# A bidirectional Mamba layer with experts on one Trainium2 core: a third working bank, SBUF operations behind odd scans, GpSimd's product with C one group at a time

## The chip, the cores and the metric

The kernel runs on one core of a Trainium2 chip. The metric is the device time of one execution in microseconds. Five engines matter: TensorE (PE; its weight loads are PEld), VectorE (DVE), ScalarE (ACT), GpSimd (POOL), and SyncE (SP), which issues the DMAs.

## The reference

The input x is 8 rows of 1024 steps of 128 values, float32. In short:

```
x = x + layernorm(mamba_pair(layernorm(x)))     # both directions of time
x = x + layernorm(experts(layernorm(x)))        # 8 experts, the 2 best per token

mamba, per direction (Di=256 channels, N=16 states, R=64):
  xz = layer_norm(x) @ W_in + b_in;  xp, z = split(xz)
  xp = silu(causal 4-tap convolution of xp)
  dt, B, C = split(xp @ W_xproj)
  delta = softplus(dt @ W_dt + b_dt)
  h[t] = exp(delta[t] * A) * h[t-1] + delta[t] * B[t] * xp[t]     # per channel and state
  y[t] = sum over states of C[t] * h[t], + xp[t] * D;  y = y * silu(z)
  out = x + y @ W_out + b_out
gate = sigmoid([fwd, bwd] @ Wg + bg);  value = [fwd, bwd] @ Wv + bv
result = (gate * value + (1 - gate) * fwd + (1 - gate) * bwd) / 2
```

## The kernel before, in words

The program has two phases, `mamba` and `experts`. The change is in `mamba` alone; `experts` starts when the last row of the first phase is stored.

`mamba` works on 8 rows one after the other. A row has 4 units: two directions by two halves of 512 steps (units 0, 1 forward, 2, 3 backward; units 1 and 3 go on from the state, the carry, which units 0 and 2 leave). A unit has 32 groups of 128 pairs of channel and state (32 channels by 4 states; 8 groups of 32 channels share four states, which is a round). So a row is 128 slots, and each slot has one scan: one instruction of DVE over 128 partitions and 512 steps (L887). Everything else is fitted around the scans:

- ScalarE makes the decay `da` = exp(delta * A) for each group (`decay`, L668), two slots ahead, into a ring of 4. It also makes three quarters of `uB` = delta * xp * B with time on the partitions (`times_b`, L655), and DVE the last quarter (L871). TensorE turns `uB` back to channels on the partitions into `bb` in PSUM (`turn_back`, L1082), two slots ahead, into a ring of 4 banks.
- The scan reads `da` (SBUF) and `bb` (PSUM), and writes `hs` (SBUF), a ring of 8 groups.
- GpSimd multiplies `hs` by C (`two_groups`, L471) for two groups in one instruction of 1024 columns, after each odd scan. In units 0 and 2 it first copies the last column of both (`carry`, L467).
- TensorE sums over states (`reduce`, L1099): 4 groups at a time into two banks Y, LAG + 3 slots behind. A scan waits for the sum of the groups 8 before it, since it overwrites them (`reduced`).
- DVE multiplies Y by silu(z) (`gate_y`, L896), TensorE applies W_out (`product_out`), and ScalarE takes the result to `fbT` (`take_out`, L676).

For each unit to come the front part runs meanwhile: x products with the four taps (`product_x`), the bias (`conv`), tanh and silu (`silu_x`, L843), the product with W_xproj (`product_dbl`, L1045), B turned (`turn_b`), the product with W_dt (`product_delta`), a softplus out of Abs, Relu, Exp and Ln with a correction by GpSimd (L444) and DVE (`softplus_sum` L855, `make_delta` L860), z (`product_z`, L1039; `silu_z`, L849), u = delta * xp by GpSimd (L453), and its turning (`turn_u`). All of this uses two banks of PSUM, W, one per half of the channels; the turning of x, `turn_b`, `product_out`, the gate and value products of the finished row and the turning of its sum use the same two banks.

PSUM has 8 banks: 4 for `bb`, 2 for Y, 2 for W.

The order on each engine is written out by hand. Each engine has a function `step` for a slot s of row b; `unit(rel)` gives the unit whose first slot is `rel` slots before s (a negative `rel` means ahead of that unit), `whole(rel)` the same for a row. Engines meet only by semaphores, and each engine's queue is strictly in order. Slots FIRST to -1 come ahead of row 0, LAST slots follow the last row. On DVE a slot begins with its scan, so an operation placed at `unit(r)` runs directly behind the scan of that slot: `unit(-36)` is slot 28 of the unit before.

## Time and profile before

| | us |
|---|---|
| median of three runs | 2789.18 (2783.96 to 2791.08) |
| the profiled execution | 2794.86 |
| its span, first to last instruction | 2793.1 |
| mean granted TensorE clock | 0.861 |
| busy: DVE / ACT / PE / POOL | 2213.1 / 2071.8 / 2040.5 / 1876.1 |
| first scan starts | 73.5 |
| last store of the first phase is issued | 2206.2 |

The span is the time from the first to the last instruction of the profiled execution; some 1.8 us of that execution's time lie outside it. Busy time counts instructions, not what they wait for inside: an instruction that has been started and is held up by another engine counts as busy. A wait that is listed for one instruction is the idle time of its engine just before it. The rows on which the argument rests stand below, behind the change.

### The profile page before, as it was taken

Reading aid. Unit: us, or ns where it says so; the run is one execution under the profiler, and the core shown is the slowest. Engines: PE = TensorE matmul, PEld = TensorE weight load, DVE = VectorE, ACT = ScalarE, POOL = GpSimd, SP = SyncE. Lnnn points to the kernel's source line nnn. Section 1 sums busy time; section 2 is a strip of 40 time slices with the busy share of each in tenths; the row PEclk is TensorE's granted clock in tenths of the full one; section 3 lists DMA queues with packets and bytes.
Section 4 is the critical chain, followed back from the end, with each engine's and each line's share of the span. In section 5 each row is a group of like instructions: output and inputs, shape, how many; then the busy total and the mean of one; then the engine's idle time right before and its main releaser. Section 6 shows DMA issues by size and latency. Waiting matters only on the chain. (4 is left out here: it accounts for less than half of the span.)

```text
span 2793.1 us, 41175 instructions
## 1 busy us (share of the span) xinstructions
PE 2040.5 (73%) x10777; PEld 1215.8 (44%) x10777; DVE 2213.1 (79%) x3360; ACT 2071.8 (74%) x4136; POOL 1876.1 (67%) x1436
## 2 busy tenths in 40 slices
PE   4777787778777877887787778777877524999930
PEld 2433443344344433443344444343444323999920
DVE  3888898989898989898988898888899554555753
ACT  4988898889888988888798889888987111566621
POOL 1677677767776776777677767766777355654776
PEclk8888999888998998899889989988897655999965
DMA  7322222222222222232222222222222335777832
GB/s 247 79 59 54 54 65 62 54 62 69 62 57 63 62 61 65 64 75 66 65 65 62 54 62 62 64 54 61 58 66 56 94 119 187 245 250 238 272 97 64
DMA packets 157573, 256.74 MB, mean 92 GB/s; under 512 B 24348, under 2 KB 66520, under 8 KB 157016
## 3 DMA queue, kind: packets, MB, share of 16 engines
q1 hardware_dynamic: 148888, 225.11, 29.1%
q0 software_dynamic: 8192, 16.79, 2.1%
q10 hardware_dynamic: 256, 12.06, 1.3%
q8 instruction: 101, 1.65, 0.3%
q14 instruction: 136, 1.11, 0.1%
HBM read 199.33 MB, written 66.60 MB: 95 GB/s over the span
## 5 line engine op out<-in xcount | busy, mean ns | idle before, releaser
L471 POOL TENSOR_TENSOR hs<-hs,Crep 128x1024 f32<-128x1024 f32 x512 | 1216.3, 2379 | 240.4 <-DVE hs L887 214.6
L1082 PEld LDWEIGHTS bb<-ident,uB 128*128 128x128 f32 x4096 | 521.5, 154 | 675.1 <-issue 379.6
L668 ACT ACTIVATE da<-Drep,negA 128x512 f32<-128x512 f32 x1024 | 731.4, 714 | 108.2 <-DVE hs L887 101.6
L1082 PE MATMUL bb<-ident,uB 128*128 128x128 f32 x4096 | 694.7, 303 | 109.5 <-DVE hs L887 97.2
L887 DVE TENSOR_TENSOR_SCAN hs<-da,bb 128x512 f32<-128x512 f32 x512 | 610.0, 1207 | 134.2 <-PE Y L1099 90.9
L887 DVE TENSOR_TENSOR_SCAN hs<-da,carry,bb 128x512 f32<-128x512 f32 x512 | 641.2, 1267 | 83.4 <-PE Y L1099 65.7
L655 ACT ACTIVATE uB<-uT,BT 128x256 f32<-128x256 f32 x1536 | 688.1, 497 | 0.0
L871 DVE TENSOR_SCALAR uB<-uT,BT 128x256 f32<-128x256 f32 x512 | 356.5, 697 | 3.1 <-ACT uT L645 3.1
L1099 PE MATMUL Y<-hs,red 128*32 128x512 f32 x2048 | 309.3, 660 | 12.2 <-POOL hs L471 11.8
L1027 PE MATMUL W<-x2T,Wk 128*128 128x512 f32 x512 | 259.2, 612 | 5.7 <-DVE Wk L828 5.0
L1039 PE MATMUL W<-x2T,Wz 128*128 128x512 f32 x128 | 98.2, 861 | 173.9 <-ACT fbT L676 173.9
L444 POOL TENSOR_TENSOR w1p<-ex,w1p 128x512 f32<-128x512 f32 x64 | 95.8, 1497 | 183.5 <-ACT w1p L633 183.5
L1898 PEld LDWEIGHTS Ob<-wbuf,hT 128*128 128x128 f32 x1472 | 192.0, 191 | 16.1 <-ACT hT L1576 0.2
L1898 PE MATMUL Ob<-wbuf,hT 128*128 128x128 f32 x1472 | 193.4, 274 | 0.0
L467 POOL COPY carry<-hs 128x2 f32<-128x2 f32 x256 | 47.6, 186 | 208.2 <-DVE hs L887 208.1
L1888 PE MATMUL Hb<-xhi,w1s 128*128 128x512 f32 x368 | 160.8, 438 | 0.0
L1478 POOL DMA_INDIRECT xg_scratch<-xln,slot x128 | 128.5, 1004 | 43.4 <-issue 36.0
L1045 PE MATMUL W<-xp,Wdbc 128*96 128x512 f32 x128 | 90.7, 799 | 90.5 <-DVE xp L843 90.5
L1504 POOL DMA_INDIRECT ya<-yg_scratch,slot x128 | 128.9, 1007 | 36.9 <-issue 36.9
L1570 ACT ACTIVATE xhi<-Tx 128x512 fp32r<-128x512 f32 x46 | 27.5, 599 | 125.6 <-PE Tx L1874 122.8
L1757 DVE TENSOR_TENSOR Ob<-Ob,wbuf 128x512 f32<-128x512 f32 x46 | 32.1, 698 | 108.8 <-PE Ob L1898 108.8
L1576 ACT ACTIVATE hT<-Hb,wbuf 128x512 f32<-128x512 f32 x184 | 116.3, 683 | 0.0
(192 smaller groups left out, 2876.1 us busy)
## 6 DMA issues: line engine op xcount, KB each, us to landing
Drep<-delta_scratch SPq DMA_DIRECT2D x256, 256.0 KB, 4.6
Crep<-c_scratch SPq DMA_DIRECT2D x512, 64.0 KB, 2.1
w1s<-w1tab_scratch SPq DMA_DIRECT2D x46, 512.0 KB, 4.0
wbuf<-wtab_scratch SPq DMA_DIRECT2D x46, 450.0 KB, 4.7
delta_scratch<-lg SPq DMA_DIRECT2D x64, 256.0 KB, 2.0
xtile<-xg_scratch SPq DMA_DIRECT2D x46, 256.0 KB, 3.0
yg_scratch<-ytile SPq DMA_DIRECT2D x46, 256.0 KB, 2.3
xn<-in_L_attn_x SPq DMA_DIRECT2D x8, 512.0 KB, 6.9
```

The lines of the kernel that those rows point to most:

```text
L471: nc.gpsimd.tensor_tensor(h, h, Crep[:, r:r + 1, :].to_broadcast([P, 2, CH]), ALU.mult) \
L655: nc.scalar.activation(uB[:, r % 2, t, :, 32 * n:32 * n + 32], uT[:, u % 2, t, :].rearrange("p (g c) -> p g c", c=32), ACT.Copy, scale=BT[ ...
L668: nc.scalar.activation(da[:, s % DEEP, :], Drep[:, k, :], ACT.Exp, scale=negA[:, at:at + 1]) \
L871: nc.vector.tensor_scalar(uB[:, r % 2, t, :, 32 * n:32 * n + 32], uT[:, u % 2, t, :].rearrange("p (g c) -> p g c", c=32), BT[:, u % 2, t, ...
L887: nc.vector.tensor_tensor_scan(directed(hs[:, s % HRING, :], d), directed(da[:, s % DEEP, :], d), directed(bb[:, s % DEEP, :], d), initial ...
L1027: product = nc.tensor.matmul(W[:, half, :], Wk[:, d, k, P * half:P * half + P], x2T[:, at:at + CH], start=(k == 0), stop=(k == TAPS - 1))
L1082: last = nc.tensor.transpose(bb[:, s % DEEP, P * t:P * t + P], uB[:, r % 2, t, k, :], ident[:, :])
L1099: last = nc.tensor.matmul(Y[32 * q:32 * q + 32, half, :], red[:, :], hs[:, s % HRING, :], start=False, stop=(r == ROUNDS - 1), skip_group_ ...
L1478: nc.gpsimd.indirect_dma_start(out=xg[b], out_offset=bass.IndirectOffsetOnAxis(slot[:, b, k, t:t + 1], 0), in_=xln[:, b, t, :], in_offset= ...
L1504: nc.gpsimd.indirect_dma_start(out=ya[:, c % NF, k, j, :], out_offset=None, in_=yg[b], in_offset=bass.IndirectOffsetOnAxis(slot[:, b, k, t ...
L1888: last = nc.tensor.matmul(Hb[:, n % HB, :], w, xx[:, g % 2, :], start=(m == 0), stop=(m == 2))
L1898: last = nc.tensor.matmul(Ob[:, q, j, :], hT[:, n % HB, P * j:P * j + P], wbuf[:, k, E_W2 + DM * f:E_W2 + DM * f + DM], start=(f == 0 and ...
```

## The change

- PSUM: `bb` has 3 banks instead of 4. The fourth is a third working bank, V. It takes the turning of x (now in two halves), `turn_b`, `product_out`, the gate product and then the value product (one after the other), and the turning of the sum (two halves). W is left to x, dbl, delta, z and u. The waits on these are changed to match. The sum of a row goes to a tensor of its own in SBUF, `ts`, instead of `tok`.
- `b_buffer` gives the bank of each slot: three in turn, with one shift at slot 41 since 128 is not a multiple of 3.
- GpSimd: `one_group` takes the place of `two_groups`: one product of 512 columns and, in units 0 and 2, one copy of one column, for each scan. `hc_ready` counts every group.
- LAG is 3 instead of 4: `reduce` comes one slot earlier, and now at the head of TensorE's step, ahead of `turn_back`.
- The order is written anew on every engine. On DVE the operations with SBUF operands alone stand behind odd slots: `times_b` goes from one instruction behind each of slots 0 to 3 (mod 8) to two behind slots 7 and 1; `make_delta` from slots 13, 14 to 13, 15; the normalising of the sum and `make_x3` to odd slots. `silu_x` goes from slots 30, 33 to 28, 30, `product_dbl` from 32, 34 to 31, 33, `turn_b` from 28 to 27 ahead. The end of a row (gate, sum, normalising, store) comes 4 to 29 slots earlier.

The diff, cut to its core:

```diff
-LAG = 4
+LAG = 3
...
+SHIFT = GROUPS + 9
+B_BUFFER = [(s + SLOTS) % 3 if s < SHIFT else s % 3 for s in range(SLOTS)]
+
+
+def b_buffer(s):
+
+    own = B_BUFFER[s]
+    return own, max(e for e in range(s - 6, s) if B_BUFFER[e % SLOTS] == own)
...
-FIRST, LAST = -72, 124
+FIRST, LAST = -72, 102
...
+    ts = sb("ts", [P, TILES, DM])
...
-    bb = pb("bb", [P, DEEP, CH])
+    bb = pb("bb", [P, 3, CH])
+    V = pb("V", [P, CH])
...
-    carry_saved = sig("carry_saved", GROUPS)
-    hc_ready = sig("hc_ready", SLOTS // 2)
+    carry_saved = sig("carry_saved", 2 * GROUPS)
+    hc_ready = sig("hc_ready", SLOTS)
...
-        def two_groups(b, s):
+        def one_group(b, s):
 
             u, g = divmod(s, GROUPS)
             direction, _ = unit_of(u)
-            h = hs[:, s % HRING:s % HRING + 2, :]
+            h = hs[:, s % HRING, :]
             r = g // RSLOTS
-            pool.wait_ge(h_ready.sem, h_ready.at(b, s + 2))
+            pool.wait_ge(h_ready.sem, h_ready.at(b, s + 1))
             if u % 2 == 0:
                 pool.sem_inc(pool_ticks.sem, 1)
                 last = CH - 1 if direction == 0 else 0
                 at = direction * GROUPS + g
-                nc.gpsimd.tensor_copy(carry[:, at:at + 2], h[:, :, last]).then_inc(carry_saved.sem, 1)
-                pool.wait_ge(carry_saved.sem, carry_saved.at(b, at // 2 + 1))
+                nc.gpsimd.tensor_copy(carry[:, at:at + 1], h[:, last:last + 1]).then_inc(carry_saved.sem, 1)
+                pool.wait_ge(carry_saved.sem, carry_saved.at(b, at + 1))
             if g % RSLOTS == 0:
                 pool.wait_ge(crep_loaded[r].sem, crep_loaded[r].at(b, 64 * (u + 1)))
-            nc.gpsimd.tensor_tensor(h, h, Crep[:, r:r + 1, :].to_broadcast([P, 2, CH]), ALU.mult) \
-                .then_inc(hc_ready.sem, 1)
+            nc.gpsimd.tensor_tensor(h, h, Crep[:, r, :], ALU.mult).then_inc(hc_ready.sem, 1)
...
-        def evacuate_x2(b):
-            act.wait_ge(x2_turned.sem, x2_turned.at(b, 1))
+        def evacuate_x2(b, c):
+            act.wait_ge(x2_turned.sem, x2_turned.at(b, c + 1))
             act.wait_ge(z_mm.sem, z_mm.at(b, 0))
-            nc.scalar.activation(x2T[:, PAD:PAD + STEPS], W[:, :, :].rearrange("p a t -> p (a t)"),
-                                 ACT.Copy).then_inc(x2T_ready.sem, 1)
+            nc.scalar.activation(x2T[:, PAD + CH * c:PAD + CH * c + CH], V[:, :], ACT.Copy).then_inc(x2T_ready.sem, 1)
...
-            if at := unit(-37):
-                conv(*at, 0)
-            if at := unit(-35):
-                tanh_x(*at, 0)
-            if at := unit(-34):
-                conv(*at, 1)
-            if at := unit(-32):
-                tanh_x(*at, 1)
-            if at := unit(-29):
+            for half in range(NH):
+                if at := unit(-40 + 2 * half):
+                    conv(*at, half)
+                if at := unit(-38 + 2 * half):
+                    tanh_x(*at, half)
+            if at := unit(-30):
                 take_dbl(*at)
-            if at := unit(-27):
+            if at := unit(-26):
                 take_bt(*at)
-                absolute(*at, 0)
-            if at := unit(-26):
-                rectified(*at, 0)
-            if at := unit(-25):
-                absolute(*at, 1)
-                rectified(*at, 1)
+            for half in range(NH):
+                if at := unit(-26 + half):
+                    absolute(*at, half)
+                    rectified(*at, half)
...
+                if at := unit(-21 + half):
+                    gate_z(*at, half)
+                if at := unit(-14 + 2 * half):
+                    take_u(*at, half)
+            if at := unit(44):
                 take_out(*at)
-            if at := unit(-21):
...
             for r in range(ROUNDS):
-                for i in range(4):
-                    if at := unit(RSLOTS * r - 8 + i):
-                        for k in range(TD * i, TD * (i + 1)):
+                for i in range(2):
+                    if at := unit(RSLOTS * r - 9 + 2 * i):
+                        for k in range(2 * TD * i, 2 * TD * (i + 1)):
                             times_b(*at, r, k)
             for half in range(NH):
-                if at := unit(-36 + 3 * half):
+                if at := unit(-39 + 2 * half):
                     if at[1] % 2 == 0:
                         fix_edge(*at, half)
-                if at := unit(-34 + 3 * half):
+                if at := unit(-36 + 2 * half):
...
                     silu_x(*at, half)
-                if at := unit(33 + 4 * half):
+                if at := unit(32 + 4 * half):
                     gate_y(*at, half)
-                if at := unit(-19 + half):
+                if at := unit(-19 + 2 * half):
                     make_delta(*at, half)
             if at := unit(-21):
                 softplus_sum(*at)
-            if at := unit(-17):
+            if at := unit(-16):
...
-        def turn(src, signal):
-            for t in range(TILES):
-                last = nc.tensor.transpose(W[:, t // 4, P * (t % 4):P * (t % 4) + P], src[:, t, :], ident[:, :])
+        def turn(src, c, signal):
+            for t in range(TILES // 2):
+                last = nc.tensor.transpose(V[:, P * t:P * t + P], src[:, TILES // 2 * c + t, :], ident[:, :])
             last.then_inc(signal.sem, 1)
 
-        def turn_x2(b):
-            pe.wait_ge(ut_ready.sem, ut_ready.at(b, 0))
-            pe.wait_ge(x2_ready.sem, x2_ready.at(b, TILES))
-            turn(tok, x2_turned)
+        def turn_x2(b, c):
+            pe.wait_ge(x2_ready.sem, x2_ready.at(b, TILES // 2 * (c + 1)))
+            if c == 0:
+                pe.wait_ge(fb_ready.sem, fb_ready.at(b, -2))
+            else:
+                pe.wait_ge(x2T_ready.sem, x2T_ready.at(b, c))
+            turn(tok, c, x2_turned)
...
         def turn_b(b, u):
             pe.wait_ge(dbl_ready.sem, dbl_ready.at(b, u + 1))
+            if u == 0:
+                pe.wait_ge(x2T_ready.sem, x2T_ready.at(b, NCH))
+            elif u == 1:
+                pe.wait_ge(fb_ready.sem, fb_ready.at(b, u - 2))
+            elif u == 2:
+                pe.wait_ge(a4_ready.sem, a4_ready.at(b - 1, 1))
+            else:
+                pe.wait_ge(sum_copied.sem, sum_copied.at(b - 1, NCH))
             for t in range(4):
-                last = nc.tensor.matmul(W[:, 1, NS * t:NS * t + NS], dbl[:, P * t:P * t + P],
+                last = nc.tensor.matmul(V[:, NS * t:NS * t + NS], dbl[:, P * t:P * t + P],
...
-            pe.wait_ge(h_ready.sem, h_ready.at(b, s - DEEP + 1))
+            own, before = b_buffer(s)
+            pe.wait_ge(h_ready.sem, h_ready.at(b, before + 1))
             for t in range(4):
-                last = nc.tensor.transpose(bb[:, s % DEEP, P * t:P * t + P], uB[:, r % 2, t, k, :], ident[:, :])
+                last = nc.tensor.transpose(bb[:, own, P * t:P * t + P], uB[:, r % 2, t, k, :], ident[:, :])
...
-                if q % 2 == 0:
-                    pe.wait_ge(hc_ready.sem, hc_ready.at(b, s // 2 + 1))
+                pe.wait_ge(hc_ready.sem, hc_ready.at(b, s + 1))
...
-        def products_gated(b, c, k, after):
-            if k == 0:
+        def products_gated(b, c, k, inside):
+            if k == 1:
+                pe.wait_ge(tg_ready.sem, tg_ready.at(b, c + 1))
+            elif c == 0:
                 pe.wait_ge(fb_ready.sem, fb_ready.at(b, UNITS))
-            if after:
-                pe.wait_ge(ut_ready.sem, ut_ready.at(b + 1, NH * (c + 1) + k + 1))
-            elif c:
-                pe.wait_ge(tg_ready.sem, tg_ready.at(b, c))
+            elif inside:
+                pe.wait_ge(fb_ready.sem, fb_ready.at(b, UNITS + 1))
+            else:
                 pe.wait_ge(a4_ready.sem, a4_ready.at(b, c))
             cut = slice(CH * c, CH * c + CH)
             weights, signal = ((Wgs, gate_mm), (Wvs, value_mm))[k]
             for d in range(2):
-                last = nc.tensor.matmul(W[:, k, :], weights[:, d, :], fbT[:, d, cut], start=(d == 0), stop=(d == 1))
+                last = nc.tensor.matmul(V[:, :], weights[:, d, :], fbT[:, d, cut], start=(d == 0), stop=(d == 1))
...
+            for m in range(RSLOTS):
+                if at := unit(LAG + 3 + 4 * m):
+                    reduce(at[0], RSLOTS * at[1] + m)
...
+                for i in range(2):
+                    if at := unit(-42 + 2 * half + i):
+                        product_x(*at, half, 2 * i)
+                        product_x(*at, half, 2 * i + 1)
+                if at := unit(-33 + 2 * half):
+                    product_dbl(*at, half)
+                if at := unit(-27 + half):
+                    product_delta(*at, half)
+            if at := unit(-27):
+                turn_b(*at)
+            for part in range(NH + 1):
+                if at := unit(41 + part):
...
+                if at := unit(-22 + half):
+                    product_z(*at, half)
+                if at := unit(-15 + 2 * half):
                     turn_u(*at, half)
             for c in range(NCH):
                 for k in range(2):
-                    if (row := whole(148 + GROUPS * c + k)) is not None:
+                    if (row := whole(143 + GROUPS * c + 4 * k)) is not None:
                         products_gated(row, c, k, inside)
-            if (row := whole(-44)) is not None:
-                turn_x2(row)
-            if (row := whole(214)) is not None:
-                turn_sum(row, inside, after)
+                if (row := whole(-49 + 4 * c)) is not None:
+                    turn_x2(row, c)
+                if (row := whole(185 + 4 * c)) is not None:
+                    turn_sum(row, c)
```

The functions `stats_gated`, `normalise_sum`, `make_x3` and `take_sum` are the same but for `ts` in place of `tok`; in `step`, only slot numbers change elsewhere.

## Rows read from the trace of the kernel before

**Rows 1.** the page's first part: busy us, share of the span, instructions of each engine
```profile
PE 2040.5 (73%) x10777; PEld 1215.8 (44%) x10777; DVE 2213.1 (79%) x3360; ACT 2071.8 (74%) x4136; POOL 1876.1 (67%) x1436
```

**Rows 2.** stretches of 727 to 994 us, opening of four units: busy us per engine
```profile
sum 44.29, PE 30.09 PEld 14.52 DVE 32.46 ACT 33.42 POOL 29.73; mean PE 7.52 PEld 3.63 DVE 8.11 ACT 8.35 POOL 7.43
```

**Rows 3.** the same, middle of the four units
```profile
sum 107.02, PE 81.23 PEld 44.72 DVE 92.63 ACT 98.62 POOL 68.14; mean PE 20.31 PEld 11.18 DVE 23.16 ACT 24.66 POOL 17.04
```

**Rows 4.** the same, last part of the four units
```profile
sum 115.00, PE 96.20 PEld 50.05 DVE 109.78 ACT 98.19 POOL 91.90; mean PE 24.05 PEld 12.51 DVE 27.45 ACT 24.55 POOL 22.97
```

**Rows 5.** groups by line, DVE, that row: count, busy us, mean ns, idle before
```profile
L887 DVE TENSOR_TENSOR_SCAN hs<-da,carry,bb 128x512 f32<-128x512 f32 x64 | 80.3, 1268 | 10.2 <-PE Y L1099 8.2 <-issue 2.0
L887 DVE TENSOR_TENSOR_SCAN hs<-da,bb 128x512 f32<-128x512 f32 x64 | 76.3, 1207 | 18.0 <-PE Y L1099 12.4 <-issue 4.5 <-PE bb L1082 1.1
L871 DVE TENSOR_SCALAR uB<-uT,BT 128x256 f32<-128x256 f32 x64 | 44.1, 689 | 0.0
L860 DVE TENSOR_TENSOR lg<-lg,w1p 128x512 f32<-128x512 f32 x8 | 14.7, 1839 | 0.0
```

**Rows 6.** waits of DVE, that row: us in total, times, longest
```profile
DVE hs L887 <- PE Y L1099: 20.6, 11, 3.3
DVE hs L887 <- issue: 6.5, 7, 2.1
...
DVE hs L887 <- PE bb L1082: 1.1, 2, 0.7
```

**Rows 7.** waits of TensorE, that row
```profile
PE W L1039 <- ACT fbT L676: 23.3, 4, 7.2
...
PE W L1045 <- DVE xp L843: 10.6, 3, 4.0
```

**Rows 8.** timeline at scan 4 of unit 1: start us, duration us
```profile
800.59 2.02 PE L1045 MATMUL W<-xp,Wdbc 128*96 128x512 f32 x2 [3.15 <-DVE xp L843]
...
805.10 1.50 PE L1099 MATMUL Y<-hs,red 128*32 128x512 f32 x8
...
806.68 1.28 DVE L887 TENSOR_TENSOR_SCAN hs<-da,carry,bb 128x512 f32<-128x512 f32 x1 [3.28 <-PE Y L1099]
```

**Rows 9.** timeline, DVE and GpSimd, 892 to 898 us
```profile
892.86 2.11 DVE L860 TENSOR_TENSOR lg<-lg,w1p 128x512 f32<-128x512 f32 x1
...
894.38 1.72 POOL L444 TENSOR_TENSOR w1p<-ex,w1p 128x512 f32<-128x512 f32 x1
...
896.04 0.18 POOL L467 COPY carry<-hs 128x2 f32<-128x2 f32 x1
...
896.26 0.67 DVE L860 TENSOR_TENSOR lg<-lg,w1p 128x512 f32<-128x512 f32 x1
896.30 2.86 POOL L471 TENSOR_TENSOR hs<-hs,Crep 128x1024 f32<-128x1024 f32 x1
```

**Rows 10.** timeline behind an odd scan, 576 us
```profile
576.32 0.33 DVE L871 TENSOR_SCALAR uB<-uT,BT 128x256 f32<-128x256 f32 x1
...
576.47 2.38 POOL L471 TENSOR_TENSOR hs<-hs,Crep 128x1024 f32<-128x1024 f32 x1 [1.42 <-DVE hs L887]
576.56 4.79 DVE L887 TENSOR_TENSOR_SCAN hs<-da,carry,bb 128x512 f32<-128x512 f32 x4
```

**Rows 11.** timeline of GpSimd after the last row's scans
```profile
2165.23 9.38 POOL L471 TENSOR_TENSOR hs<-hs,Crep 128x1024 f32<-128x1024 f32 x4 [0.95 <-DVE hs L887]
2183.08 1.26 POOL L479 TENSOR_TENSOR sfb<-fbT 128x512 f32<-128x512 f32 x1 [8.47 <-ACT fbT L676]
```

**Rows 12.** timeline, DVE and GpSimd, 1101 us
```profile
1101.37 0.37 DVE L871 TENSOR_SCALAR uB<-uT,BT 128x256 f32<-128x256 f32 x1
...
1101.56 1.31 POOL L453 TENSOR_TENSOR u<-lg,xp 128x512 f32<-128x512 f32 x1
1101.67 2.29 DVE L936 TENSOR_TENSOR x<-tok,x 128x1024 f32<-128x1024 f32 x1
```

**Rows 13.** timeline of ScalarE at the last row's gate
```profile
2185.08 0.69 ACT L683 ACTIVATE tg<-W,halfbg 128x512 f32<-128x512 f32 x1 [2.08 <-PE W L1137]
```

176 lines of the change are left out of this document (63 added, 113 removed).

## The prediction

> **What bounds the kernel now.** I read the page's busy shares first, then one row of the input in stretches, then who waits for whom, then single places of the timeline.
>
> The first part of the page [rows 1] shows no engine full: the Vector engine (DVE) has the largest share, 79% over the whole span. The span has two phases. The second (the experts, from about 2207 us) is not touched, so all that counts is the first: eight rows of 128 scans each. I cut one row (727 to 994 us) at the same scans of its four units of 32 (the first unit at 727.29, 738.65 and 767.50, the others alike) and read the sum lines; they add up to 44.29 + 107.02 + 115.00 = 266.3 us [rows 2 to 4], 2.08 us a scan. A scan takes 1207 ns, or 1267 with a carry [rows 5], and they overlap at their ends: four with a carry run in 4.79 us [rows 10], so one is issued every 1.20, without carry every 1.13.
>
> The stretches: opening, scans 0 to 3: 44.29/4 = 11.07 us a unit, and no engine is full: DVE 8.11, ScalarE 8.35, TensorE 7.52, GpSimd 7.43 [rows 2]. Middle, scans 4 to about 15: 26.76 us, ScalarE 24.66, DVE 23.16 [rows 3]: ScalarE, with two table loads and the softplus, nearly sets the pace. Last, the other 16 scans: 28.75 us, DVE 27.45, ScalarE 24.55 [rows 4]: DVE sets it. Together 66.6 a unit.
>
> DVE's own waits in that row come to 31 us, 20.6 of them before a scan that waits for the sums on TensorE (Y), 6.5 marked "issue", which stand among the ScalarE-heavy scans 13 and 14 [rows 6]. TensorE in turn waits 23.3 us for fbT to be evacuated from the bank that z needs and 10.6 us for xp before the dbl product [rows 7]. How one becomes the other is seen at scan 4 of a unit: TensorE idles 3.15 us until xp is there (800.59), so the sums start only at 805.10, and scan 4 starts at 806.68 after 3.28 us of idling [rows 8]. Such waits come 11 times in the row, at scan 4 and again at 8 or 9 and 0.
>
> The rest of DVE's loss is hidden inside its busy time. The TENSOR_SCALAR uB<-uT,BT takes 0.33 us alone [rows 10], but 689 ns on average; lg<-lg,w1p takes 0.67 alone [rows 9] and 1839 ns on average [rows 5]. That is 64 x 0.36 + 8 x 1.17 = 23 + 9.4, and with the normalising and x3 some 34 us a row (an estimate). The timeline shows why: the operation that begins at 892.86 while GpSimd works takes 2.11 us, and GpSimd's own operation that follows is in turn longer by 0.46 (1.72 against 1.26) [rows 9, 11]. 
>
> **The change part by part.**
>
> *1. Third working bank and the new order.* A bank V takes what used W by turns (x2 transposes, B, out, gate and value, sum). Gone are TensorE's wait of z for fbT and, by the moved steps, the wait for xp: silu_x now stands at slots 28 and 30, its products at 31 and 33, and before TensorE comes to the second of them it has a transpose behind it that waited for scan 32, so xp is there. The reduction goes ahead of the transposes and one slot earlier. What is late next in the opening is ScalarE, 8.35 us of work. I take 8.6 us instead of 11.07: -2.5 a unit, -9.9 a row; bounds 0 (the stall only moves) and -2.7 a unit (ScalarE's floor). In the middle ScalarE covers everything: 26.76 against 24.66 of work, from which I take -0.7 a unit, -2.8 a row; bounds 0 and -8.4. The last stretch has no idle time to give. The smaller parts (x2 and the sum in two halves, two more ScalarE copies a row) cost some 0.3 us of ScalarE, nothing here.
>
> *2. Three banks for the scan's input instead of four.* A transpose for scan s now waits for scan s-3, leaving two scans (2.3 us) of cover where there were three. A step of TensorE that holds a reduction, a transpose and two x products can outlast that. Waits for bb were two in the row, 1.1 us together, the longest 0.7 [rows 6]. I take three such waits more, 1.6 us a row; bounds 0 and +8 (0.7 at three steps of each unit). No row of before shows three banks.
>
> *3. GpSimd's product one group at a time.* Now 1024 columns back to back take 9.38/4 = 2.345 us; 512 columns take 1.26 alone [rows 11]. So 128 x 1.25 = 160 against 64 x 2.345 = 150: +10 us a row. The carry copy, in units 0 and 2 only, comes once per group: its product starts 0.26 us after it [rows 9], 32 more of them: +8.3. GpSimd goes from 29.73 + 68.14 + 91.90 = 190 us a row [rows 2 to 4] to about 208, under 260: it does not set the pace on average. What it gains is latency: the last product of a group of four is done 1.4 us after its scan instead of 2.5. That is inside part 1.
>
> The Trainium skill, page "GPSIMD Engine Reference", section 3.1, measures 4497 ns for 2048 columns; in proportion 512 would be 1.12 us, an estimate of that page by which the row would be 144 us instead of 150 and the split would be free of charge. The trace's 1.26 us for this size speaks against it; either way it is off the path.
>
> *4. SBUF operations behind odd scans.* uB<-uT,BT now comes as a pair behind scans 7 and 1 of every eight, 32 pairs a row; lg<-lg,w1p, softplus_sum, the normalising and x3 also go behind odd scans. Behind an odd scan GpSimd of before was idle, and DVE came first: at 576.32 the TENSOR_SCALAR took 0.33 while the product began at 576.47 [rows 10]. With one product per scan this is so after no scan. In units 1 and 3 (no copy): product s-1 starts 0.15 us after scan s and ends at 1.41, scan s gives way at 1.20, so the first of the pair waits 0.2; GpSimd's product s then asks before the second of the pair does and holds it for 1.24. The trace has exactly that order: TENSOR_SCALAR at 1101.37, GpSimd at 1101.56, and the next DVE operation, begun 1101.67, takes 2.29 us: it waits until GpSimd is done at 1102.87, 1.20 us [rows 12]. A pair so costs 0.2 + 1.24 = 1.43 to 1.44. In units 0 and 2 the product ends at 0.15 + 0.26 + 1.24 = 1.65, the scan gives way at 1.13: the first waits 0.5 and the second slips in between copy and product: 0.7. Per row 16 x 1.43 + 16 x 0.7 = 34, and 13 single operations and four normalising pairs by 0.2 to 0.7 each, 8: 42 against 34 now, +7.6. Where ScalarE sets the pace (three of eight pairs) it costs nothing: +4.8 on the path. Bounds: no blocking at all -20; a GpSimd that is behind, so that the first waits half a product more, +17.5.
>
> *5. Waits that are added.* The reduction stands at the head of TensorE's step and waits for GpSimd; the transposes of the later scans and all products queue behind it, and DVE after them. In units 0 and 2 GpSimd needs 1.5 us a group, scans 1.13, so this wait grows to the ring's limit in the last stretch and is then GpSimd's pace: 16 x 1.5, one u product (1.26) and some 3 us of DVE's turns are 28.3 us, under the 28.75 of now: 0, with +2 a row as upper bound. The value product waits for the tanh three slots earlier, the B transposes for a bank V emptied at least a slot before, ScalarE for x3 17 slots after it is made, and SP only issues the residual load and the store of x3 earlier in its queue: 0 each, covered by two slots of some 4 us.
>
> *Sum.* -9.9 - 2.8 + 1.6 + 4.8 = -6.3 us a row, eight rows: -50. Behind the last scan GpSimd ends 1 us earlier, but the value product now waits for the tanh (0.69 us [rows 13]) and its semaphore, twice, and the sum is turned in two halves: net +2. The profiled execution took 2794.9 us (span 2793.1 and 1.8 around it), so 2747; the median of the runs is 5.7 below it: **2741 us**. The likeliest case's own range is 2715 to 2775.
>
> **Rivals.**
>
> *A: the blocks do not reach the path.* If the ring of eight and ScalarE's lead absorb them (part 4 at 0), the opening goes to its floor (-10.8) and the middle gives 4: -14.8 a row, -118 + 2, so 2673. For it: ScalarE is 86% busy in the row and would then be the bound at 230 of 251. Against: in the last stretch DVE has no idle time, every block there was paid.
>
> *B: slower. GpSimd is always behind, and each pair pays twice.* Place: the last stretch of each unit. In units 0 and 2 a product with its copy takes 1.5 us, a scan 1.13; in 1 and 3 1.25 against 1.20. Once behind, a DVE operation arrives in the middle of a product. Part 4 at +17.5, all of it on the path, parts 1 and 2 as before: +6.4 a row, 2789 + 51 + 2 = 2842. It decides from about +11 a row on the path. For it: the copies, and all DVE blocks so far. Against: the ring lets DVE run only four or five scans ahead, and ScalarE's stretch lets GpSimd catch up in every unit.
>
> *C: no change.* The stalls of the opening reappear as waits for bb with three banks and for ScalarE (part 1 at a half, part 2 at +4): within 8 us of 2789.
>
> **Chances.** Forecast 0.45, A 0.19, B 0.26, C 0.10. A difference under 0.3% (8 us) can't be told from none. The forecast's range lies under 2781 but for its tail: faster 0.62; same 0.11; slower 0.27. The range that leaves out two in ten: 2655 to 2830.
>
> **What would show it.** Right: scan 4's wait for Y and TensorE's waits for fbT and xp gone; DVE idle a row down from 31 to about 16; uB<-uT,BT no shorter than 0.69 on average, with values near 1.5 for the second of a pair in odd units; products of 1.26 us, busy GpSimd near 208 a row; period 260. Wrong: uB<-uT,BT near 0.35 (A), or over 0.95 with GpSimd over 90% busy (B); waits for bb of over 5 us a row (part 2 mis-sized); waits for Y as now (C).

## The result and the profile after

The changed kernel takes 2782.73 us (median of 19 runs, 2773.72 to 2787.95), the kernel before 2789.73 on the same occasions (19 runs, 2783.55 to 2798.30). The ratio is 0.997, 95% interval 0.9961 to 0.998: faster by 7 us, where 48 were forecast. The profiled execution took 2774.91 us (span 2773.2).

The page's first part of the changed kernel, to be held against [rows 1]: DVE's busy time is the same to 2 us, GpSimd's is up by 125.

```profile
PE 2047.9 (74%) x10777; PEld 1176.6 (42%) x10777; DVE 2211.0 (80%) x3360; ACT 2080.5 (75%) x4152; POOL 2001.4 (72%) x2204
```

Four units in a row of the changed kernel (857.22 to 1122.4 us), cut at scans 4 and 16 as in [rows 2 to 4]: opening, middle, last part. For an exact comparison of the last two, the two rows behind them are of the kernel before with the cut at scan 16 to the scan (there it stood up to a scan earlier): middle and last part.

```profile
sum 27.88, PE 20.71 PEld 9.54 DVE 26.50 ACT 20.56 POOL 21.47; mean PE 5.18 PEld 2.39 DVE 6.63 ACT 5.14 POOL 5.37
...
sum 116.48, PE 86.54 PEld 44.88 DVE 96.28 ACT 110.11 POOL 87.70; mean PE 21.63 PEld 11.22 DVE 24.07 ACT 27.53 POOL 21.93
...
sum 120.84, PE 101.68 PEld 50.66 DVE 111.62 ACT 100.73 POOL 96.49; mean PE 25.42 PEld 12.67 DVE 27.91 ACT 25.18 POOL 24.12
```

```profile
sum 108.87, PE 81.53 PEld 44.81 DVE 94.49 ACT 100.47 POOL 69.87; mean PE 20.38 PEld 11.20 DVE 23.62 ACT 25.12 POOL 17.47
...
sum 113.14, PE 95.85 PEld 50.00 DVE 107.95 ACT 96.45 POOL 90.24; mean PE 23.96 PEld 12.50 DVE 26.99 ACT 24.11 POOL 22.56
```

The opening is down from 44.29 us to 27.88, further than forecast (34.4). The middle is up by 7.6 and the last part by 7.7, which gives nearly all of it back. In the middle ScalarE is now busy for 110.11 of 116.48 us.

Groups of one row (770 to 1035 us), DVE and GpSimd: count, busy us, mean ns, idle before. They answer to [rows 5, 11].

```profile
L887 DVE TENSOR_TENSOR_SCAN hs<-da,carry,bb 128x512 f32<-128x512 f32 x64 | 79.1, 1262 | 5.8 <-issue 5.3 <-PE bb L1082 0.4
L887 DVE TENSOR_TENSOR_SCAN hs<-da,bb 128x512 f32<-128x512 f32 x65 | 76.8, 1206 | 15.8 <-issue 8.4 <-PE bb L1082 7.3
L872 DVE TENSOR_SCALAR uB<-uT,BT 128x256 f32<-128x256 f32 x64 | 43.9, 725 | 0.0
L861 DVE TENSOR_TENSOR lg<-lg,w1p 128x512 f32<-128x512 f32 x8 | 10.2, 1279 | 0.0
...
L483 POOL TENSOR_TENSOR hs<-hs,Crep 128x512 f32<-128x512 f32 x129 | 165.9, 1295 | 29.4 <-DVE hs L887 23.9 <-POOL carry L479 0.3
L479 POOL COPY carry<-hs 128x1 f32<-128x1 f32 x64 | 15.2, 237 | 10.4 <-DVE hs L887 10.2
```

Waits of DVE and of TensorE in that row, against [rows 6, 7]: us in total, times, longest.

```profile
DVE hs L887 <- issue: 13.8, 10, 2.4
DVE hs L887 <- PE bb L1082: 7.8, 8, 3.0
DVE lg L856 <- ACT lg L651: 6.4, 4, 1.7
DVE W L837 <- ACT W L585: 2.3, 2, 1.5
...
PE bb L1082 <- DVE hs L887: 45.6, 35, 4.5
PE Y L1098 <- POOL hs L483: 4.0, 6, 1.2
```

No scan waits for Y any more, and TensorE's waits for fbT and xp are gone, as forecast. But DVE still idles 30.5 us in the row (31 before). What stands there now is bb (7.8 against 1.1) and ScalarE. "Issue" is ScalarE here: each of these 10 scans begins within 0.2 us of the end of its own `da` on ScalarE. The timeline of the same kernel around scans 11 to 13 shows two of them (start us, duration us, idle before in brackets):

```profile
875.21 1.06 ACT L634 ACTIVATE ex<-ex 128x1024 f32<-128x1024 f32 x1
...
876.18 0.70 ACT L679 ACTIVATE da<-Drep,negA 128x512 f32<-128x512 f32 x1
...
876.79 0.89 ACT L666 ACTIVATE uB<-uT,BT 128x256 f32<-128x256 f32 x2
876.97 1.22 DVE L887 TENSOR_TENSOR_SCAN hs<-da,bb 128x512 f32<-128x512 f32 x1 [1.80 <-issue]
...
877.59 1.13 ACT L639 ACTIVATE w1p<-ex,ones 128x1024 f32<-128x1024 f32 x1
...
878.63 1.14 ACT L651 ACTIVATE lg<-ex,ones 128x1024 f32<-128x1024 f32 x1
...
879.67 0.71 ACT L679 ACTIVATE da<-Drep,negA 128x512 f32<-128x512 f32 x1
879.88 1.22 DVE L856 TENSOR_TENSOR lg<-lg,rl 128x1024 f32<-128x1024 f32 x1 [1.69 <-ACT lg L651]
...
882.23 1.28 ACT L733 ACT_TABLE_LOAD   x1
...
883.52 0.72 ACT L679 ACTIVATE da<-Drep,negA 128x512 f32<-128x512 f32 x1
...
884.33 1.22 DVE L887 TENSOR_TENSOR_SCAN hs<-da,bb 128x512 f32<-128x512 f32 x1 [2.09 <-issue]
```

ScalarE has no gap. The scans at 876.97 and 884.33 begin 0.09 us behind the end of their `da` (876.18 + 0.70, 883.52 + 0.72), and `softplus_sum` at 879.88 begins 0.11 us behind the end of the Ln (878.63 + 1.14).

The pairs behave as the prediction said, at a somewhat lower price. In an odd unit (start us, duration us):

```profile
792.95 1.61 DVE L872 TENSOR_SCALAR uB<-uT,BT 128x256 f32<-128x256 f32 x2
793.11 1.31 POOL L483 TENSOR_TENSOR hs<-hs,Crep 128x512 f32<-128x512 f32 x1 [0.42 <-DVE hs L887]
```

1.61 us for two operations that take 0.59 together when nothing is in their way: the first runs, GpSimd's product comes in 0.16 us after it, and the second runs behind the product.

### The profile page after: what moved, and what is told of

Its sections match the earlier page's. It is cut to its first block and busy times, and to the rows that moved or that the text cites. A ratio compares the mean times of both kernels' runs of the same rounds, so it can differ in the third digit from the quotient of the medians.

```text
span 2773.2 us, 42982 instructions
## 1 busy us (share of the span) xinstructions
PE 2047.9 (74%) x10777; PEld 1176.6 (42%) x10777; DVE 2211.0 (80%) x3360; ACT 2080.5 (75%) x4152; POOL 2001.4 (72%) x2204
## 5 line engine op out<-in xcount | busy, mean ns | idle before, releaser
L483 POOL TENSOR_TENSOR hs<-hs,Crep 128x512 f32<-128x512 f32 x1024 | 1315.2, 1295 | 230.5 <-DVE hs L887 186.6
L1082 PE MATMUL bb<-ident,uB 128*128 128x128 f32 x4096 | 660.7, 292 | 401.1 <-DVE hs L887 377.4
L1082 PEld LDWEIGHTS bb<-ident,uB 128*128 128x128 f32 x4096 | 474.6, 147 | 911.0 <-DVE hs L887 621.9
L887 DVE TENSOR_TENSOR_SCAN hs<-da,carry,bb 128x512 f32<-128x512 f32 x512 | 631.1, 1262 | 45.6 <-issue 31.9
L1098 PE MATMUL Y<-hs,red 128*32 128x512 f32 x2048 | 392.6, 678 | 32.2 <-POOL hs L483 32.2
L1023 PE MATMUL W<-x2T,Wk 128*128 128x512 f32 x512 | 243.3, 599 | 5.3 <-DVE Wk L829 5.3
L456 POOL TENSOR_TENSOR w1p<-ex,w1p 128x512 f32<-128x512 f32 x64 | 81.3, 1271 | 188.3 <-ACT w1p L643 188.3
L1887 PEld LDWEIGHTS Ob<-wbuf,hT 128*128 128x128 f32 x1472 | 191.8, 191 | 17.1 <-issue 1.3
L1887 PE MATMUL Ob<-wbuf,hT 128*128 128x128 f32 x1472 | 193.6, 275 | 0.5 <-ACT hT L1565 0.5
L479 POOL COPY carry<-hs 128x1 f32<-128x1 f32 x512 | 120.2, 235 | 79.3 <-DVE hs L887 78.0
L1098 PEld LDWEIGHTS Y<-hs,red 128*32 128x32 f32 x2048 | 54.1, 113 | 204.1 <-POOL hs L483 153.5
L1023 PEld LDWEIGHTS W<-x2T,Wk 128*128 128x128 f32 x512 | 88.9, 193 | 71.9 <-issue 66.2
```

The source lines that it names most:

```text
L483: nc.gpsimd.tensor_tensor(h, h, Crep[:, r, :], ALU.mult).then_inc(hc_ready.sem, 1)
L887: nc.vector.tensor_tensor_scan(directed(hs[:, s % HRING, :], d), directed(da[:, s % DEEP, :], d), directed(bb[:, b_buffer(s)[0], :], d), i ...
L1023: product = nc.tensor.matmul(W[:, half, :], Wk[:, d, k, P * half:P * half + P], x2T[:, at:at + CH], start=(k == 0), stop=(k == TAPS - 1))
L1082: last = nc.tensor.transpose(bb[:, own, P * t:P * t + P], uB[:, r % 2, t, k, :], ident[:, :])
L1098: last = nc.tensor.matmul(Y[32 * q:32 * q + 32, half, :], red[:, :], hs[:, s % HRING, :], start=False, stop=(r == ROUNDS - 1), skip_group_ ...
L1887: last = nc.tensor.matmul(Ob[:, q, j, :], hT[:, n % HB, P * j:P * j + P], wbuf[:, k, E_W2 + DM * f:E_W2 + DM * f + DM], start=(f == 0 and ...
```

## The experiments

Each is named by what it changes; times are medians, with the ratio to the kernel before as run beside it on the same chip. Where two runs of different rounds are compared, the difference is that of their ratios times 2790. The diffs are cut to their main lines (what changes with them, semaphore counts above all, is left out), marked by "...". A stretch table over 16 units of each trace, made from the start of every scan (scans 257 to 768), holds them together:

```
us a unit                       opening  middle   last    sum   time   ratio
before                            11.09   27.22  28.19  66.50   2790   1
one group (e6)                     9.34   26.90  26.95  63.19   2688   0.962
 + three banks for bb (e9)         9.36   26.80  28.24  64.40   2738   0.981
 + V and the new order (e4)        7.73   28.35  28.76  64.84   2735   0.980
 + pairs = the changed kernel      6.83   29.10  30.19  66.13   2783   0.997
```

Each line of it adds one part of the change. So the parts, added in this order, are worth -106, +53, -2 and +47 us. They sum to -8 by construction, since each is a step from one line to the next. In another order the prices differ: one product per group instead of one per two is worth 106 us in the kernel before, 88 in the changed kernel (e2), and 123 in the changed kernel with single uB operations (e7 against e4).

**First round: what took the gain of the opening?** Theory S: ScalarE, in the middle. Theory G: the blocks between DVE and GpSimd.

*e1*, the changed kernel with ScalarE's two correction passes of the softplus cut to 8 of their 512 columns (the correction of the others is left out; the first pass is shown):

```diff
...
-            nc.scalar.activation(w1p[:, :, :], ex[:, :, :], ACT.Identity, bias=ones[:, 0:1])
+            nc.scalar.activation(w1p[:, :, 0:8], ex[:, :, 0:8], ACT.Identity, bias=ones[:, 0:1])
...
```

> The changed kernel, but the two ScalarE passes of the softplus correction (w1p = ex + 1, then w1p - 1) are made on 8 of 512 columns per half instead of all, so that part of delta is not computed; all waits stay. It takes some 1.7 us of ScalarE's work out of scans 8 to 16 of each unit. Theory S (ScalarE's cluster in the middle of a unit sets its pace, and the opening's gain was given back there): 32 units x 1.7 = 54 us less than the changed kernel, near 2730. Theory G (GpSimd's product in halves and the SBUF operations it blocks took the gain): within 8 us of 2783.

Measured: 2730.25 us, ratio 0.978 (0.9763 to 0.9796): -53 against the changed kernel. S holds, at the time that it named: the middle fell from 29.10 to 27.86 us a unit, which is 40 of the 53 us.

*e2*, the changed kernel with GpSimd's product for two groups at a time again; *e3*, with the product on half of the columns (the rest isn't multiplied by C); *e4*, with one uB operation behind each of slots 7, 0, 1, 2 of every eight instead of two behind 7 and 1:

```diff
# e2
...
-            nc.gpsimd.tensor_tensor(h, h, Crep[:, r, :], ALU.mult)
+            nc.gpsimd.tensor_tensor(h, h, Crep[:, r:r + 1, :].to_broadcast([P, 2, CH]), ALU.mult)
# e3
...
+            nc.gpsimd.tensor_tensor(h[:, 0:CH // 2], h[:, 0:CH // 2], Crep[:, r, 0:CH // 2], ALU.mult)
# e4
...
-                for i in range(2):
-                    if at := unit(RSLOTS * r - 9 + 2 * i):
-                        for k in range(2 * TD * i, 2 * TD * (i + 1)):
+                for i in range(4):
+                    if at := unit(RSLOTS * r - 9 + i):
+                        for k in range(TD * i, TD * (i + 1)):
```

> The changed kernel with GpSimd's product (and carry copy) made for two groups at a time again, everything else as changed. Theory S: ScalarE still sets the middle; only the last stretch can change, so within 15 us of 2783. Theory G: the split is what cost the gain, so at least 30 us less, near 2745, the time that was forecast without part 3.

> The changed kernel, but GpSimd multiplies only the first 256 of 512 columns of each group by C (the rest is summed without C). A product takes about 0.7 instead of 1.28 us. Theory G: GpSimd's load and the blocks behind it fall by nearly a half, so 60 to 120 us less than 2783. Theory S: only what the blocked operations cost outside the middle comes back, about 5 pairs a unit at 0.5 us: up to 50 us less, and the middle of a unit (scans 4 to 16) stays at its length.

> The changed kernel with DVE's four uB operations of a round behind slots 7, 0, 1, 2 (mod 8), one each, instead of two behind 7 and two behind 1. The forecast's pair rule (the second of a pair waits for a whole product in units 1 and 3): each single one waits about 0.2 to 0.5 us, uB<-uT,BT falls from 0.73 to some 0.6 us on average, and 2 us a row or 15 us in all come back. If the pair is not what costs: the same time within 8 us and the same mean.

Measured: e2 2870.98 us, ratio 1.0286 (1.0268 to 1.0303), 88 above the changed kernel, which neither theory had; e3 2672.88, ratio 0.9573 (0.9557 to 0.9589), -110, in the range of G (the middle, which S had unchanged, fell from 29.10 to 27.80 us a unit); e4 2735.36, ratio 0.9803 (0.9787 to 0.9819), -47, three times what was expected of it. One thing stands behind the three. A pair in an odd unit of e2, then of e3 (timelines, start us, duration us), beside that of the changed kernel above:

```profile
875.43 2.70 DVE L872 TENSOR_SCALAR uB<-uT,BT 128x256 f32<-128x256 f32 x2
875.59 2.39 POOL L483 TENSOR_TENSOR hs<-hs,Crep 128x1024 f32<-128x1024 f32 x1 [2.59 <-DVE hs L888]
```

```profile
644.40 1.06 DVE L872 TENSOR_SCALAR uB<-uT,BT 128x256 f32<-128x256 f32 x2
...
644.55 0.75 POOL L483 TENSOR_TENSOR hs<-hs,Crep 128x256 f32<-128x256 f32 x1 [0.44 <-DVE hs L887]
```

With products of 0.75, 1.31 and 2.39 us a pair takes 1.06, 1.61 and 2.70 (the medians over 64 pairs in odd units are 1.06, 1.70 and 2.69): the product plus some 0.30. The second operation pays for one whole product. That is the rule of the Trainium skill, page "SBUF — State Buffer", section "SBUF: two separate sides", that the lock of the shared ports is held for the whole instruction; these three rows agree with it.

**Second round: is that the kernel's or the order's?** *e5*, the kernel before with the uB operations in pairs behind slots 1 and 3; *e6*, the kernel before with the product and carry copy of one group; *e7*, the changed kernel with both undone (e2 and e4 together); *e8*, e4 and besides ScalarE's two correction passes made by one DVE operation:

```diff
# e5
...
-                for i in range(4):
-                    if at := unit(RSLOTS * r - 8 + i):
+                for i in range(2):
+                    if at := unit(RSLOTS * r - 7 + 2 * i):
# e6
...
-            nc.gpsimd.tensor_tensor(h, h, Crep[:, r:r + 1, :].to_broadcast([P, 2, CH]), ALU.mult)
+            nc.gpsimd.tensor_tensor(h, h, Crep[:, r, :], ALU.mult)
# e8, on DVE behind scan 9, in place of softplus_one and softplus_back on ScalarE
...
+            nc.vector.tensor_scalar(w1p[:, :, :], ex[:, :, :], 1.0, -1.0, ALU.add, ALU.add)
```

> The kernel before with DVE's uB operations two behind slots 1 and 3 of every eight instead of one behind each of slots 0 to 3; nothing else is changed. Theory P (the second operation of a pair waits for one whole product of GpSimd, here 1024 columns, 2.38 us): in units 1 and 3 a pair takes 2.7 us, in all the mean of one operation goes from 0.69 to 0.85-0.95 us, DVE's busy time up by 80 to 130 us, of which about half to nearly all reaches the end: 2830 to 2890. Rival R (the 47 us that un-pairing gave in the changed kernel belong to that kernel's own order, above all its three banks): within 20 us of 2790.

> The kernel before with GpSimd's product and carry copy for one group at a time; nothing else is changed. Theory P: with single uB operations each now meets a product of 1.26 us instead of 2.34, so their mean falls from 0.69 to about 0.5 us (-90 us of DVE's busy time), and lg<-lg,w1p from 1.84 to about 1.3 us (-35); half of that or more reaches the end: 2700 to 2760. GpSimd's own busy time goes up by about 18 us a row without effect. Rival R (the product's size costs nothing on the path, as the prediction put it): 2785 to 2795. Rival L (the longer GpSimd load sets the pace in units 0 and 2): slower than 2795.

> The changed kernel with both undone: product for two groups at a time, and one uB operation behind each of slots 7, 0, 1, 2 instead of two behind 7 and 1. What is left is the third working bank and the rest of the new order. Theory P: pairs were what made the two-group product so dear (2871); with single operations it costs about what it costs in the kernel before: the mean of a uB operation 0.65 to 0.75 us, time 2750 to 2790, and its distance to the kernel before is the whole worth of the third bank and the new order. Rival Q (the two-group product is dear because the reduction comes one slot earlier and waits for it, LAG 3): 2820 to 2850, with waits for hs or Y on TensorE.

> The changed kernel with one uB operation behind each of slots 7, 0, 1, 2, and ScalarE's two correction passes of the softplus (1 + ex, minus 1; 2 x 1024 columns a unit) made by one operation of DVE behind scan 9. Theory S (ScalarE's cluster around scans 9 to 15 holds DVE up, and DVE has room there): the two gains add in part: 2700 to 2725. Rival (DVE's own 1.2 us and the block that it meets, 32 times, cost as much as ScalarE's passes gave, up to 58 us): 2725 to 2745.

Measured: e5 2834.06, ratio 1.015 (1.0127 to 1.0173); e6 2688.18, ratio 0.9621 (0.9598 to 0.9643); e7 2858.77, ratio 1.0245 (1.0203 to 1.0288); e8 2675.24, ratio 0.957 (0.9544 to 0.9595).

e5 is at the low end of theory P: pairs cost 40 us in the old order too, with two-group products. (With such products in the new order, e2 against e7, they cost only 11 us: there the single operations too take 835 ns on average over the whole run, 699 in the kernel before.) e6 went beyond what P expected: of all parts of the change the one that was priced at nothing on the path brought 106 us by itself. Its groups over 600 to 1664 us:

```profile
L871 DVE TENSOR_SCALAR uB<-uT,BT 128x256 f32<-128x256 f32 x272 | 126.9, 467 | 0.0
L860 DVE TENSOR_TENSOR lg<-lg,w1p 128x512 f32<-128x512 f32 x32 | 33.6, 1051 | 0.0
```

Against 689 and 1839 ns in [rows 5]: a single operation that meets a product waits for the rest of 1.29 us, not of 2.38. DVE's busy time falls from 2213.1 to 2086.8 us in the page, by 126; 106 reach the end. DVE's idle time does not fall: over the 16 units it is 33.3 us a row, against 30.9 before. So the gain lies in the shorter blocks inside DVE's operations; earlier sums, or TensorE's granted clock, which is higher as well (0.92 against 0.89 over these units), would have shown in DVE's idle time.

e7 refutes P's 2750 to 2790 and lies above Q's 2820 to 2850 too. Q's mechanism shows only in part: between 600 and 1664 us TensorE's reduction waits 39.0 us for GpSimd's hs there (17.1 in the changed kernel). Together with e6 it says more: with two-group products the changed kernel's banks and order stand 68 us behind the kernel before, with one-group products (e4 against e6) 51. So the third working bank, with the bank that it takes from bb, and the new order were together not the gain but a loss. e8 went below its theory (2700 to 2725): DVE's one operation in place of ScalarE's two passes is worth 65 us against e4, and the rival, that DVE would pay for it as much, is refuted.

**Third round: banks or order?** *e9*, e6 and besides three banks for bb, the fourth left empty; *e10*, e6 and besides the reduction one slot earlier, at the head of TensorE's step; *e11*, e4 with the reduction back behind turn_back and one slot later; *e12*, e6 and the DVE operation of e8:

```diff
# e9
...
-    bb = pb("bb", [P, DEEP, CH])
+    bb = pb("bb", [P, 3, CH])
# e10 (e11 the other way round)
...
-LAG = 4
+LAG = 3
+            for m in range(RSLOTS):
+                if at := unit(LAG + 3 + 4 * m):
+                    reduce(at[0], RSLOTS * at[1] + m)
             if at := slot(-2):
                 turn_back(*at)
```

> The kernel before with the one-group product (2688 us) and, besides, three banks for bb instead of four, with the changed kernel's own b_buffer; the fourth bank stays empty and no order is changed. Theory N (the third working bank is paid with waits for bb; they went from 6.8 us in 1064 us with four banks to 40 in the changed kernel with single operations): waits for bb of 25 to 45 us in 1064, time 2710 to 2755, which would be most or all of the 47 us by which the changed kernel with single operations (2735) stands behind 2688. Rival O (it is the new order of slots, not the banks): within 8 us of 2688, waits for bb under 12 us.

> The kernel before with the one-group product (2688 us) and, besides, the reduction one slot earlier (LAG 3) and at the head of TensorE's step, ahead of turn_back and skip; four banks, no other order changed. The waits of scans for Y are 68 us in 1064 there. Theory Y (the earlier reduction alone removes a part of the scans' waits for Y): waits for Y under 50, time 2665 to 2685. Rival H (a reduction at the head of the step waits for GpSimd and holds up turn_back, so what is won at Y comes back as waits for bb): waits for bb over 20 us in 1064, time 2690 to 2720.

> The changed kernel with single uB operations (2735 us) and, besides, the reduction back at its old place: one slot later (LAG 4) and behind turn_back. Theory H (reduction at the head is part of the loss of the new order): 2705 to 2728, waits for bb under 30 us in 1064. Rival N (three banks alone make the waits for bb): within 8 us of 2735, or above.

> The kernel before with the one-group product (2688 us) and ScalarE's two correction passes of the softplus made by one DVE operation behind scan 9; four banks and the old order. In the changed kernel with single operations the same edit took 2735 to 2675, -60. Theory: ScalarE sets the middle here as well (26.50 us a unit against 26.47 in the kernel before): -30 to -60, 2630 to 2660. Rival (here the waits of the middle are for the sums Y and not for ScalarE, so they stay): 2675 to 2690.

Measured: e9 2738.47, ratio 0.981 (0.9781 to 0.9838); e10 2689.96, ratio 0.9621 (0.9596 to 0.9646); e11 2777.35, ratio 0.9948 (0.9931 to 0.9965); e12 2662.10, ratio 0.9532 (0.9514 to 0.9549).

e9: the time of theory N, by another wait than it named. Waits of TensorE and DVE, 600 to 1664 us, in e6 and then in e9:

```profile
PE bb L1081 <- DVE hs L886: 26.1, 35, 2.6
...
DVE hs L886 <- PE Y L1097: 68.0, 47, 3.6
...
DVE hs L886 <- PE bb L1081: 6.8, 7, 1.4
```

```profile
PE bb L1092 <- DVE hs L896: 96.2, 114, 4.0
...
DVE hs L896 <- PE Y L1108: 96.2, 79, 3.6
...
DVE hs L896 <- PE bb L1092: 7.1, 5, 2.0
```

With three banks `turn_back` for slot s+2 can't start before scan s-1 is done. TensorE stands there 96.2 us instead of 26.1, and the reduction is queued behind it: scans wait for Y 96.2 us instead of 68.0, and for bb as long as before (7.1, 6.8). I had looked for the price of a bank in the wait that carries its name.

But that wait by itself is not the price. By the stretch table the whole loss of e9 stands in the last part of the units, and the last parts of units 10 and 11 (counted from 0 through all rows), in e6 and then in e9, show two cases (stretch, length, busy us and instructions of PE, PEld, DVE, ACT, POOL, then TensorE's granted clock as a share of 2.4 GHz, and the DMA's share and GB/s):

```profile
728.33:753.92 25.59, 22.48 (x137) 13.08 (x138) 24.24 (x45) 23.97 (x49) 24.31 (x34) 1.00 0.41 97
791.61:817.72 26.11, 22.33 (x116) 11.64 (x116) 24.13 (x27) 21.17 (x43) 23.96 (x19) 0.87 0.50 121
```

```profile
749.89:775.45 25.56, 22.27 (x132) 12.26 (x132) 24.28 (x44) 23.45 (x47) 24.28 (x34) 1.00 0.43 95
810.76:839.73 28.97, 22.99 (x118) 11.41 (x116) 25.13 (x27) 21.90 (x44) 24.95 (x20) 0.88 0.45 106
```

In unit 10, at the full clock, three banks cost nothing; in unit 11, with part of the stretch at 1.2 GHz in both kernels, they cost 2.86 us. Units 1 to 30 show the same: in the 6 in which both kernels hold the full clock, TensorE waits for scans 3.2 us a unit instead of 0.5, and yet the last part is as long (within 0.03 us) and the scans wait for Y as long (1.1 us). In the 16 in which e9's mean clock there is lower by more than 0.05, e9 takes 2.3 us longer; in the 5 in which the two differ by less and neither is full, 1.8 us; in the 3 in which e9's is the higher, 1.5 us less. So in this stretch the fourth bank is cover for the times in which TensorE runs slower. Over the 16 units of the table the mean clock is 0.92 in e6 and 0.90 in e9; whether the wait at three banks itself brings the clock down is not shown.

The Trainium skill, page "Perfetto Trace Analysis", section "Matmul Optimizations", advises to use all 8 PSUM banks; e9 leaves one empty and loses 53 us, which agrees; but e4, which fills it with V (and has the new order besides), is at the same time: with the bank in use again the time did not come down.

e10 and e11 show the other side. With four banks the reduction's place is worth nothing (2688.2, 2690.0): the scans' waits for Y are gone, as theory Y had it, and waits for bb have come in their place (41.2 us instead of 6.8 between 600 and 1664 us), as rival H had it, at the very edge of H's time. With three banks the place is worth 40 us (e11 against e4): theory H of e11 is refuted and its rival N holds. In e11 TensorE's `turn_back` waits 193.6 us for scans (162.2 in e4) and scans wait 76.1 us for Y (none in e4, where the reduction does not stand behind `turn_back`).

e12 is the fastest version, 4.7% under the kernel before and 4.4% under the changed one; e8 is near it. The same edit gave 65 us in the new order (e4 to e8) and 25 in the old one (e6 to e12, a little under the 30 expected at least): in the new order more hangs on ScalarE's middle. What was put there, by four units each of e9 and e4 (opening, middle and last part):

```profile
sum 36.77, PE 27.72 PEld 12.67 DVE 30.05 ACT 33.30 POOL 28.63; mean PE 6.93 PEld 3.17 DVE 7.51 ACT 8.32 POOL 7.16
...
sum 106.50, PE 82.57 PEld 44.45 DVE 87.64 ACT 101.30 POOL 78.27; mean PE 20.64 PEld 11.11 DVE 21.91 ACT 25.32 POOL 19.57
...
sum 111.84, PE 96.62 PEld 49.87 DVE 101.54 ACT 93.51 POOL 100.47; mean PE 24.16 PEld 12.47 DVE 25.38 ACT 23.38 POOL 25.12
```

```profile
sum 30.38, PE 21.56 PEld 10.38 DVE 27.17 ACT 22.14 POOL 22.79; mean PE 5.39 PEld 2.60 DVE 6.79 ACT 5.54 POOL 5.70
...
sum 113.55, PE 87.92 PEld 44.38 DVE 89.95 ACT 108.22 POOL 84.13; mean PE 21.98 PEld 11.09 DVE 22.49 ACT 27.05 POOL 21.03
...
sum 115.42, PE 98.86 PEld 51.54 DVE 105.46 ACT 99.09 POOL 99.85; mean PE 24.72 PEld 12.88 DVE 26.37 ACT 24.77 POOL 24.96
```

ScalarE's busy time in the opening falls from 33.30 to 22.14 us, and rises in the middle from 101.30 to 108.22 of 113.55 and in the last part from 93.51 to 99.09. The opening gives 6.4 us of its length, the middle takes 7.1 back and the last part 3.6 (2.1 by the table's 16 units).

The -2 us of V and the new order is itself a balance: with the reduction late they cost 39 us (e11 against e9, which both have three banks and the late reduction), and the early reduction gives 40 back (e4 against e11).

What is open: which of the moved ScalarE and TensorE operations carries the 39 us (V alone, without the new slots, was not run), and what lowers TensorE's clock more often in e9 than in e6.

## Why the prediction was wrong

The sign was right and the size was not, and the sign was luck: with GpSimd's product for two groups kept, the changed kernel takes 2870.98 us (e2), more than the kernel before, so that it came out faster rests on a part that the prediction priced at nothing. Two large errors stood against each other. DVE's own account shows both: its idle time was forecast to fall from 31 to about 16 us a row and stayed at 30.5, and the time lost inside its operations was forecast to rise from 34 to 42 us a row, while its busy time stayed the same (2213.1, 2211.0). By the prediction's own parts:

- **Part 1, third working bank and new order: the step that failed.** The chain of waits was read rightly: scan 4's wait for Y and TensorE's for fbT and xp are gone, and the opening is 4.3 us a unit shorter, more than the 2.5 forecast. But the gain was booked as net: -12.7 us a row with the middle, -101 in all. Measured, V and the order together are worth -2 us (e4 against e9; the intervals leave some 9 us either way), the end of its own bounds at which the stall only moves. ScalarE's 8.35 us in the opening was taken as a floor that stays there. It was not a floor: ScalarE's busy time went from the opening into the middle and the last part, which ScalarE and DVE already filled [rows 3, 4]. The middle, forecast to give 0.7 us a unit, took 1.5 (e9 to e4; 1.9 from the kernel before to the changed one). That ScalarE sets the middle is shown by e1 and e8; that the moved operations alone made it longer is argued from the busy times. An operation that leaves an idle stretch isn't free in the stretch that it goes to.
- **Part 2, three banks: the term was mis-sized.** Forecast +1.6 us a row, +13 in all; measured +53 (e9), 6.6 a row. It lies inside the bounds (0 to +8). I counted only waits named bb, which hardly rose from e6 to e9 (6.8 to 7.1 us), though the sign that was named for this term, over 5 us a row, did show in the changed kernel (7.8). The working, that a step of TensorE can outlast two scans, took TensorE at one pace: at the full clock three banks cost nothing in the last part, and the bill comes where its clock is lower.
- **Part 3, one group at a time: mis-sized, the largest term.** Forecast 0 on the path; measured -106 (e6). Busy GpSimd went up as worked out (1876.1 to 2013.4 us in the page of e6, 17 a row; forecast 18) and did no harm: that step held. What was missing is what part 4 itself contained: if a DVE operation waits for the product that it meets, half the product is half the wait for every single operation. The rows for it stood there: a mean of 689 ns against 0.33, blocks up to 2.11 us [rows 5, 9, 10].
- **Part 4, behind odd scans: right in its mechanism, mis-sized in the end.** A pair was priced at 1.43 and 0.7 us above its own time; measured, over 64 pairs each of the changed kernel, 1.14 in odd units and 0.44 in even ones (means of 1.73 and 1.03 us against 0.59; in odd units the first operation takes 0.18 over its 0.33, near the 0.2 forecast, and the second 0.96 over its own instead of 1.24). The mean of uB<-uT,BT, 725 ns, is "no shorter than 0.69", as said. But it was compared with the kernel before as a whole (42 against 34 us a row), which mixes two things: smaller products, a gain of 106, and pairs, a loss of 47 (e4) or 40 (e5). Against single operations the pairs are a loss wherever they were run (47, 40, and 11 in e2 against e7): the pairs protect a first operation that had less to lose and expose a second one to a whole product.
- **Part 5, added waits: held.** Waits of the reduction for hs are 4.0 us a row, on TensorE.
- **The tail: held.** From the last scan to the end it is 2.5 us more, beside 1.6 ahead of the first scan.

Summed by the runs: -2 + 53 - 106 + 47 = -8 us; forecast: -101 + 13 + 0 + 38 + 2 = -48. Rival C (the stalls reappear as waits for bb and for ScalarE) described what the waits show: DVE idles as long as before, with bb and ScalarE in the place of Y, though its sign, waits for Y as now, did not come. Its time, within 8 us of 2789, holds the measured one; it was given 0.10. It came to that time by other terms: the gain of 106 us from the smaller products stood in no case.

## What to carry to other kernels

Where two engines exclude each other, price each operation with the length of the other engine's instruction that it meets; here the cure that gave most was to make those shorter, and the next not to put two exposed operations in a row. A buffer less need not be paid in the wait that has its name: look at what stands in the queue behind the instruction that waits for it, and at the stretches in which that engine is at its slowest, since it is there that the buffer was cover. When work moves out of an idle stretch, add its busy time to the stretch that receives it before booking the gain, for every engine.

## What the runs showed of the hardware

That one DVE operation of 0.33 us can cost 1.2 or 2.4 us was in the trace of before (of 512 TENSOR_SCALAR, 55 take 1.1 to 1.4 us and 23 over 2.2). New is how exact the rule is: a pair in an odd unit takes the product's length plus some 0.30 us, for products of 0.75, 1.31 and 2.39 us. New too is how far the length of GpSimd's instruction alone moves the time: the same 65536 columns a row with 17 us more of GpSimd's busy time, and 106 us less for the kernel.
